# Routed products of the first sequence written by tile and fetched by token, gathers up to 24 tiles ahead, and a first attention that begins on half of the tokens

### What does this kernel compute?

```python
def attn(x):                                  # b = 2, l = 1024, dim = 128, h = 16 heads, d = 8
    q, k, v = x @ wq, x @ wk, x @ wv          # reshaped to b, l, h, d
    Q, K = relu(rope(q)), relu(rope(k))
    kv_cumsum = cumsum(einsum('blhd,blhm->blhdm', K, v), axis=1)
    k_cumsum = cumsum(K, axis=1)
    out = einsum('blhd,blhdm->blhm', Q, kv_cumsum) / (einsum('blhd,blhd->blh', Q, k_cumsum)[..., None] + EPS)
    return out.reshape(b, l, dim) @ wo

def ffn(x):
    scores = softmax(xf @ gate_w.T)
    _, sel = top_k(scores + expert_bias, 2)
    # each token, times its score, goes through its 2 chosen experts; the products are added by token
    ye = (silu(xe @ w1[e]) * (xe @ w3[e])) @ w2[e]
    ...

x = x + 0.5 * ffn(layernorm(x))
x = x + attn(layernorm(x))
x = x + 0.5 * ffn(layernorm(x))
```

### Which lines change?

The products of s = 0 and 2 (`WRITTEN`) are no longer scattered. ScalarE writes them to HBM by tile, four tiles to a plain DMA, six DMAs in all; once all are written, GpSimd fetches them straight into `back` by 16 indirect DMAs, one for each of 8 token blocks and each of its 2 experts, at row numbers (`slot_row`) that the routing works out. For s = 0 they are issued in groups of four after tiles 24, 25, 26 and 31, for s = 2 one after each of the tiles 24 to 39. The products of s = 1 and 3 are scattered as before, those of s = 1 from tile 32 on, two to a tile until they have caught up. `xs` has 24 buffers; gathers go ahead by up to 24 tiles, as far as the routing is done. The attention of sequence 0 combines and normalises its first half of the tokens first (from tile 33 of the run on); combines 2 and 3 and the second normalise stand between its first chunks. The four combines of sequence 1 stand ahead of the second run of tiles, and its attention begins at the first tile of it.

```diff
--- before.py
+++ after.py
@@ -38,8 +38,11 @@
 H, HD = 16, 8
 VW = HD + 1
 LN_EPS, DEN_EPS, THETA = 1e-5, 1e-6, 10000.0
-RING = 8
+RING = 24
 LEAD = 6
+WRITTEN = (0, 2)
+Y_PIECE = 4
+Y_PIECES = -(-NT // Y_PIECE)
 XT_RING = 3
 W_RING = 4
 PAIRS = TOPK * TB
@@ -95,16 +98,15 @@
 CHOOSE_A, CHOOSE_B, CHOOSE_C, PLACE_A, PLACE_B, PLACE_C, PLACE_D, PLACE_E = range(8)
 STAGES = ROUTE + PLACE_E + 1
 ALONE = (NORMALISE_2,)
-SECOND = 0
-AHEAD = 1
-BACK = 5
+FIRST_STEPS = ([NORMALISE, FIRST_CHUNK, HALVES, HALVES + 1, COMBINE + 2, HALVES + 2, HALVES + 3,
+                COMBINE + 3, NORMALISE + 1] + list(range(HALVES + 4, STAGES)))
 
 
 def plan():
 
 
     order = []
-    fetched, routed = 0, 0
+    fetched, routed, spread_to = 0, 0, 0
 
     def fetch(upto):
 
@@ -127,7 +129,31 @@
             else:
                 order.append(("stage", b, k))
 
-    def turns(r, beside):
+    def tiles_fetched(r, i):
+
+        if r == 0:
+            return min(i + LEAD + 1 + 2 * max(0, i) // 3, RUN)
+        if i < NT:
+            return min(2 * max(0, i) + LEAD + 1, RING + i)
+        return RUN
+
+    def products_spread(r, i):
+
+        if i == RUN:
+            return RUN
+        if r == 0:
+            return NT + 2 * max(0, i - NT - 8) if NT + 2 * (i - NT - 8) < i - 1 else i - 1
+        return max(NT, i - 1)
+
+    def spread(r, upto):
+
+        nonlocal spread_to
+        while spread_to < r * RUN + upto:
+            if spread_to // NT not in WRITTEN:
+                order.append(("spread", spread_to))
+            spread_to += 1
+
+    def turns(r, beside, moved):
         for i in range(-2, RUN + 1):
             order.append(("hidden", r, i - 1))
             for step in beside.get((i, 1), ()):
@@ -136,17 +162,18 @@
             for step in beside.get((i + 1, 0), ()):
                 step()
             order.append(("down", r, i))
-            fetch(min(r * RUN + i + LEAD + 1, (r + 1) * RUN))
-
-    def attention(b, k, beside, at):
-
-
-        for i in at:
-            for part in range(2):
-                if k < STAGES and (part == 0 or k != HALVES) and (part == 1 or k not in ALONE):
-                    beside[i, part] = [lambda k=k: stages(b, k, k + 1)]
-                    k += 1
-        return k
+            order.extend(moved.get(i, ()))
+            spread(r, products_spread(r, i))
+            fetch(r * RUN + tiles_fetched(r, i))
+
+    def place(steps, beside, slots):
+
+        steps = list(steps)
+        for i, part in slots:
+            if steps and (part == 0 or steps[0][1] != HALVES) and (part == 1 or steps[0][1] not in ALONE):
+                b, k = steps.pop(0)
+                beside[i, part] = [lambda b=b, k=k: stages(b, k, k + 1)]
+        return steps
 
     order += [("norm_stats", 0), ("normalise", 0, 0), ("gate",), ("normalise", 0, 1), ("tables",), ("norm_stats", 1)]
     order += [("logits", 0, 0), ("logits", 0, 1)]
@@ -159,23 +186,25 @@
     fetch(LEAD)
 
     beside = {(2 + k, 1): [lambda k=k: route(1, k)] for k in range(CHOOSE_B, PLACE_E + 1)}
-    k = attention(0, COMBINE, beside, range(NT + 1 + BACK, RUN + 1))
-    turns(0, beside)
-
-    begun = COMBINE
-    while k < STAGES:
-        stages(0, k, k + 1)
-        if k == NORMALISE_2B:
-            stages(1, COMBINE, COMBINE + AHEAD)
-            begun = COMBINE + AHEAD
-        k += 1
+    place([(0, COMBINE), (0, COMBINE + 1)], beside, [(NT + 6, 1), (NT + 8, 1)])
+    slots = [(i, part) for i in range(NT + 10, RUN + 1) for part in range(2)]
+    left = place([(0, k) for k in FIRST_STEPS], beside, slots)
+    moved = {i: [("fetch_back", 0, g)] for i, g in zip((NT + 1, NT + 2, NT + 3, NT + 8), range(GROUPS))}
+    turns(0, beside, moved)
+
+    for b, k in left:
+        stages(b, k, k + 1)
     fetch(RUN + LEAD)
+    stages(1, COMBINE, COMBINE + GROUPS)
 
     beside = {}
-    attention(1, begun, beside, range(SECOND, NT))
+    slots = [(i, part) for i in range(NT) for part in range(2)]
+    left = place([(1, k) for k in range(NORMALISE, STAGES)], beside, slots)
+    assert not left
+    moved = {NT + 1 + i: [("fetch_back_one", 2, i)] for i in range(PAIRS)}
     for g in range(GROUPS):
-        beside[NT + 1 + BACK + g, 1] = [lambda g=g: order.append(("combine", BATCH, g))]
-    turns(1, beside)
+        beside[NT + 11 + 4 * g - (g == GROUPS - 1), 1] = [lambda g=g: order.append(("combine", BATCH, g))]
+    turns(1, beside, moved)
     order.extend(("combine", BATCH + 1, g) for g in range(GROUPS))
     return order
 
@@ -208,6 +237,8 @@
     rows_scr, y_scr = ([nc.dram_tensor(f"{n}_scr{b}", [ROWS_ID + tiles * P, D], F32).ap() for b in range(BATCH)]
                        for n, tiles in (("rows", 1), ("y", NT)))
     rows_tok, y_tok = ([a[0:ROWS_ID].rearrange("(p r) d -> p (r d)", p=P) for a in scr] for scr in (rows_scr, y_scr))
+    y_slots = nc.dram_tensor("y_slots", [P * NT, D], F32).ap()
+    y_lanes = y_slots.rearrange("(p r) d -> p (r d)", p=P)
     TW = TOPK * D
     x_tok = x.rearrange("b (t p) d -> b p t d", p=P)
     out_tok = out.rearrange("b (t p) d -> b p t d", p=P)
@@ -289,6 +320,7 @@
         rows = sb("rows", [P, BATCH, TB, TOPK, D])
         back = sb("back", [P, BATCH, TB, TOPK, D])
         xs = sb("xs", [P, RING, D])
+        slot_row = sb("slot_row", [P, PAIRS], I32)
         silu = sb("silu", [P, 2, HC * P])
         hid = sb("hid", [P, 2, HC * P])
         xs_t = sb("xs_t", [P, XT_RING, P])
@@ -325,7 +357,7 @@
             logits_ok shifted_ok expo_ok picked_ok rank_ok
             expert_ok rows_ok xt_tr xt_ok up_w_pad up1_ok up3_ok silu_ok hid_ok
             y_ok ysb_ok qkv_ok roped_ok v_ok qk_ok q_tr qt_ok kv_ok sums_mm
-            times_ok parts_mm den_ok past_ok state_ok attn_ok attn_tr attnt_ok proj_ok x_ok own_v own_x summed_ok out_st v_ones minus_ok""".split()
+            times_ok parts_mm den_ok past_ok state_ok attn_ok attn_tr attnt_ok proj_ok x_ok own_v own_x summed_ok out_st v_ones slot_row_ok y_written minus_ok""".split()
         S = {n: sem(n) for n in names}
         xs_in = [sem(f"xs_in{i}") for i in range(RING)]
         w_in = [sem(f"w_in{i}") for i in range(W_RING)]
@@ -333,10 +365,18 @@
         x_in = [[sem(f"x_in{b}_{h}") for h in range(2)] for b in range(BATCH)]
         rows_out, y_out = ([sem(f"{n}{b}") for b in range(BATCH)] for n in ("rows_out", "y_out"))
 
-        stats_ok, aggr_ok, var_ok, rstd_ok, xn_ok, xnt_tr, xnt_ok = (
+        stats_ok, aggr_ok = ([[sem(f"{n}{b}_{norm}") for norm in range(3)] for b in range(BATCH)] for n in ("stats_ok", "aggr_ok"))
+        var_ok, rstd_ok, xn_ok, xnt_tr, xnt_ok = (
             [sem(f"{n}{b}") for b in range(BATCH)]
-            for n in ("stats_ok", "aggr_ok", "var_ok", "rstd_ok", "xn_ok", "xnt_tr", "xnt_ok"))
+            for n in ("var_ok", "rstd_ok", "xn_ok", "xnt_tr", "xnt_ok"))
+        y_fetched = [sem(f"y_fetched{i}") for i in range(GROUPS)]
         y_back = [[sem(f"y_back{b}_{i}") for i in range(GROUPS)] for b in range(BATCH)]
+
+        def back_in(s, i):
+
+            if s in WRITTEN:
+                return y_fetched[i], 16 * TG * TOPK * (WRITTEN.index(s) + 1)
+            return y_back[1][i], 16 * (s // BATCH + 1)
 
         FFN_1, ATTN, FFN_2 = range(3)
         HALF = TB // 2
@@ -395,14 +435,9 @@
                 for n in range(n0, n1):
                     load_weights(n)
 
-            at = [(s + 1) * NT + 4 + W_RING for s in range(BATCH)]
-            weights(0, at[0])
-            load_back(0)
-            weights(at[0], RUN)
+            weights(0, RUN)
             load_back(1)
-            weights(RUN, RUN + at[0])
-            load_back(2)
-            weights(RUN + at[0], 2 * RUN)
+            weights(RUN, 2 * RUN)
             store_out(0)
             load_back(3)
             store_out(1)
@@ -447,11 +482,15 @@
                 g.indirect_dma_start(y_scr[b], bass.IndirectOffsetOnAxis(ap=row_i[:, b, j:j + 1], axis=0),
                                      y_sb[:, b, j, :], None).then_inc(y_out[b], 16)
 
-            def turn(r, i):
-                if i >= 2:
-                    spread_y(r * RUN + i - 2)
-                if i == RUN:
-                    spread_y(r * RUN + RUN - 1)
+            def fetch_back(s, i):
+
+                if i == 0:
+                    g.wait_ge(S["y_written"], 16 * Y_PIECES * (WRITTEN.index(s) + 1))
+                t, k = divmod(i, TOPK)
+                at = k * TB + t
+                g.indirect_dma_start(back[:, 0, t, k, :], None, y_slots,
+                                     bass.IndirectOffsetOnAxis(ap=slot_row[:, at:at + 1], axis=0)
+                                     ).then_inc(y_fetched[t // TG], 16)
 
             def rope_sum(b, c):
                 n = b * TB + c
@@ -493,8 +532,13 @@
                         root(args[0], FFN_1, h)
                 elif what == "fetch":
                     fetch(*args)
-                elif what == "down":
-                    turn(*args)
+                elif what == "spread":
+                    spread_y(*args)
```

(45 more changed lines are left out.)

### What does the profiler show before the change?

The page is one execution under the profiler, slowest core; times in us unless marked ns, Lnnn a source line. Parts: engine busy times, 40 slices in busy tenths (PEclk is TensorE's granted clock), DMA queues, the critical chain, the costliest instruction groups (busy, mean ns, idle before and its releaser), DMA issues.

```text
span 389.4 us, 8183 instructions
## 1 busy us (share of the span) xinstructions
PE 317.6 (82%) x2281; PEld 283.6 (73%) x2281; DVE 219.5 (56%) x808; ACT 147.7 (38%) x435; POOL 241.0 (62%) x237
## 2 busy tenths in 40 slices
PE   2546999999787999998854799998896899898770
PEld 2445989998676888877743687887785799798760
DVE  6771783222192898975684658888749522521213
ACT  2462565443323323223651333232256354343320
POOL 3216677777786777782228386868664477777730
PEclk9999999999968999999975889999999999999985
DMA  7627787776661322223038423232335586976605
GB/s 211 132 108 207 209 257 249 208 218 187 194 228 60 101 69 85 76 85 90 20 130 287 134 67 89 64 90 66 103 108 168 185 238 189 314 209 189 192 33 162
DMA packets 44201, 58.52 MB, mean 150 GB/s; under 512 B 6776, under 2 KB 38016, under 8 KB 44160
## 3 DMA queue, kind: packets, MB, share of 16 engines
q1 hardware_dynamic: 36832, 41.22, 36.2%
q0 software_dynamic: 5888, 12.07, 9.9%
q10 hardware_dynamic: 1440, 4.72, 3.3%
HBM read 46.58 MB, written 11.40 MB: 149 GB/s over the span
## 4 chain that ended last, share of the span: by engine, by line
PE 39%; POOL 20%; DVE 15%; DMA 13%; issue 7%; ACT 4%; SPq 1%; ACTq 0%; POOLq 0%; DVEq 0%
PE bank L576 14%; PE bank L604 9%; POOL xs L439 7%; POOL kv L470 7%; PE bank L636 6%; DMA xs<-rows_scr,row_from 6%; POOL y_scr L447 6%; DMA y_scr<-y_sb,row_i 2%; DMA back<-y_scr 2%; PE bank L588 2%; DVE at_lane L1006 2%; PE bank L521 2%; PE bank L532 2%; DVE hid L1032 2%; DMA consts_sb<-consts 1%
## 5 line engine op out<-in xcount | busy, mean ns | idle before, releaser
L576 PE MATMUL bank<-xs_t,w_up 128*128 128x128 f32 x1104 | 150.6, 288 | 9.5 <-DVE hid L1032 5.5
L576 PEld LDWEIGHTS bank<-xs_t,w_up 128*128 128x128 f32 x1104 | 140.1, 202 | 17.5 <-DVE hid L1032 6.6
L447 POOL DMA_INDIRECT y_scr<-y_sb,row_i x92 | 91.3, 993 | 53.3 <-ACT y_sb L779 34.7
L439 POOL DMA_INDIRECT xs<-rows_scr,row_from x92 | 89.8, 976 | 48.0 <-issue 22.4
L1032 DVE TENSOR_TENSOR hid<-silu,bank 128x384 f32<-128x384 f32 x92 | 50.7, 551 | 93.4 <-PE bank L576 88.6
L604 PE MATMUL bank<-w_sb,hid 128*128 x552 | 82.1, 287 | 3.9 <-DVE own L1107 1.8
L604 PEld LDWEIGHTS bank<-w_sb,hid 128*128 128x128 f32 x552 | 72.0, 199 | 7.4 <-issue 5.8
L767 ACT ACTIVATE silu<-bank 128x384 f32<-128x384 f32 x92 | 45.1, 490 | 59.9 <-PE bank L576 56.8
L775 ACT ACTIVATE xs_t<-bank 128x128 f32<-128x128 f32 x92 | 25.3, 276 | 48.9 <-PE bank L588 48.8
L636 PE MATMUL bank<-kv,consts_sb 128*128 128x288 f32 x128 | 38.0, 420 | 3.9 <-POOL kv L470 3.6
L779 ACT ACTIVATE y_sb<-bank 128x128 f32<-128x128 f32 x92 | 25.5, 277 | 41.1 <-PE bank L604 39.8
(11 more groups left out here) (103 smaller groups left out, 295.6 us busy)
## 6 DMA issues: line engine op xcount, KB each, us to landing
w_up<-in_L_ffn_w_dram SPq DMA_DIRECT2D x184, 176.0 KB
rows_scr<-rows ACTq DMA_DIRECT2D x8, 512.0 KB, 3.9
back<-y_scr SPq DMA_DIRECT2D x14, 256.0 KB, 4.0
xs<-rows_scr,row_from POOLq DMA_INDIRECT x92
y_scr<-y_sb,row_i POOLq DMA_INDIRECT x92
x_sb<-in_L_attn_x_dram SPq DMA_DIRECT2D x4, 256.0 KB, 4.3
w_sb<-in_L_ffn_w_dram SPq DMA_DIRECT2D x2, 512.0 KB, 7.0
out_dram<-x_sb SPq DMA_DIRECT2D x8, 128.0 KB, 2.5
```

Source lines behind the costliest of these rows:

```text
L439: g.indirect_dma_start(xs[:, n % RING, :], None, rows_scr[b], bass.IndirectOffsetOnAxis(ap=row_from[:, b, j:j + 1], axis=0)).then_inc(xs_i ...
L447: g.indirect_dma_start(y_scr[b], bass.IndirectOffsetOnAxis(ap=row_i[:, b, j:j + 1], axis=0), y_sb[:, b, j, :], None).then_inc(y_out[b], 16)
L576: ins = pe.matmul(up_bank[:, c * P:(c + 1) * P], w_up[:, n % W_RING, w, c * P:(c + 1) * P], xs_t[:, n % XT_RING, :], start=True, stop=True)
```

### How long did it take before?

| | before |
|---|---|
| time, median of 3 runs | 389.07 us (386.22 to 389.16) |
| profiled execution: time, span | 391.23 us, 389.4 us |
| TensorE busy | 317.6 us, 82% |
| VectorE busy | 219.5 us, 56% |
| ScalarE busy | 147.7 us, 38% |
| GpSimd busy | 241.0 us, 62% |
| 92 gathers `xs<-rows_scr` | 89.8 us of GpSimd, 976 ns each |
| 92 scatters `y_scr<-y_sb` | 91.3 us of GpSimd, 993 ns each |
| chain that ended last | PE 39%, POOL 20%, DVE 15%, DMA 13%, issue 7% |

### What did the forecast say?

GpSimd's indirect DMA queue was taken to bound plain tiles, a dependency chain the attention, with a hole between. About 12 us earlier at the second half, 6 and 1 more, 7 given back: 380.5 us, range 372 to 389.

### Did it help?

The kernel now needs 6.3% more time.

The changed kernel takes 412.94 us (median, 410.77 to 414.43) against 388.22 us: a ratio of 1.063, 95% interval 1.058 to 1.068. It is slower by 25 us, where 8 us faster was forecast. The two profiled executions, from which all that follows is read, took 410.77 us and 391.23 us; their spans lie 19.5 us apart.

What follows compares the result with a forecast made beforehand.

Steps and rivals of the forecast that it cites:

- "+3 us" for the inserted steps: Inside sequence 0's attention, two combines and a normalise now stand between chunks, forecast to add 3 us.
- "-3 us" for lighter chunks: In sequence 0's attention, later chunks have one indirect DMA fewer, forecast to save 3 us.
- the gathers and scatters of GpSimd bound the plain tiles: First run's plain tiles: gather plus scatter cost 2.57 us, TensorE about 2.12; 11 tiles save 0.45 us each, 5 us.
- the first attention starts 9 us earlier: Sequence 0's attention: the hole after the last scatter and read back shrinks, so it starts 9 us earlier.
- the turn between the runs gets 3 us shorter: Between the two runs of tiles, weights no longer queue behind a read back, forecast to save 3 us.
- sequence 1's attention starts about 6 us earlier after its first tile: Second run of tiles: the combines precede it, so its attention starts about 6 us earlier after the first tile.
- its chunks save 1 us: Sequence 1's attention: later chunks lose their indirect DMAs, forecast to save 1 us more.
- GpSimd owes 62 indirect DMAs at the end: From the last sequence's first gather: 23 gathers, 16 fetches, 23 scatters, 79 us against 72 before; 7 us given back.
- The tail after it: After the last scatter, forecast near 367.5 us, the tail of 11 us stays, giving a span of 379 us.
- The way to slower that was named: Third products' combines wait on VectorE behind GpSimd's backlog, first half's gain is half as large: 393 us; slower 0.09.

### Why was the prediction wrong?

The main cause was not in the forecast at all. A chunk of the attention is issued in two halves, each in a slot between a tile's products: one slot lies between the up and the down product, the other ahead of the next up product. Three steps put one by one between the first chunks of sequence 0's attention shift the halves of the later chunks by one slot, so that each tile's down product comes right behind the half chunk that writes the other columns of its PSUM bank. TensorE then waits 1.3 us a chunk for VectorE to read them, and a chunk takes 7.97 us and not 6.5. With the first halves held to their old place between up and down product, and nothing else edited, the kernel went from 1.063 to 1.031 times the kernel before, which is half of the loss, 10.8 us of the span. The opposite run agrees: the kernel before, with only this order turned round, takes 1.042 times its time, and 11.8 us of that arise in the chunks. A third run agrees too: with the three steps moved ahead of the chunks the changed kernel takes 1.028 times.

The step of the forecast that failed most is its balance inside this attention, "+3 us" for the inserted steps and "-3 us" for lighter chunks. From the first chunk's reduction to the last it was 61.1 us after against 45.7 before, 15.4 us more. The last five distances between reductions, where nothing is inserted and only the halves are turned, make 7.0 of these (39.8 us against 32.9). The first two, where the inserted steps stand, make 8.5 (21.3 us against 12.8); TensorE waited there 1.3 us for the same read of its bank and 1.4 us for the rows of the second normalise. With the halves put right the first two took 23.1 us and the last five 31.4. So the steps cost 10 us there, an empty half slot among them, and not 3, and the lighter chunks saved 1.5 us and not 3.

The other steps of the forecast, in its order:

- That the gathers and scatters of GpSimd bound the plain tiles, so that 11 tiles save 0.45 us each, was wrong. VectorE took up the 24th tile at 90.08 us before and at 90.22 us after: TensorE did a tile every 2.12 us in both. GpSimd was busy without a pause, and both its scatters and its gathers fell behind by 0.45 us a tile: from the start of a gather to the copy of its transposed rows it took 9.3 us at the 9th tile and 4.1 us at the 25th. But the six tiles that the gathers had ahead lasted to the end of the plain tiles. From 42 to 98 us TensorE waited for a gather twice, 1.1 us in all. What GpSimd's backlog did delay was the last scatter, and with it the read back: there the chain that ended last follows GpSimd from 83.9 us on.
- That the first attention starts 9 us earlier was wrong: 1.2 us (first `rope_sum`, its first step on GpSimd, at 118.72 us against 119.94), a tile further on. Most scatters of the kernel before were issued while the tiles went by. The 16 fetches start only when all products are written, at 94.03 us, and take 1.26 us of GpSimd each. With the attention started on all tokens, these had landed at 120.08 us, where the four plain loads of the kernel before were issued from 102.9 to 104.3 us and landed within 3.6 to 5.2 us. Starting on half of the tokens hides part of this. Yet when the input of the first `rope_sum` was ready, at 115.7 us, GpSimd had a fetch and two scatters to finish ahead of it:

```profile
115.18 0.94 POOL L491 DMA_INDIRECT back<-y_slots,slot_row  x1 [0.30 <-issue]
116.43 1.00 POOL L482 DMA_INDIRECT y_scr<-y_sb,row_i  x1 [0.30 <-issue]
117.73 0.98 POOL L482 DMA_INDIRECT y_scr<-y_sb,row_i  x1 [0.30 <-issue]
118.72 0.74 POOL L499 TENSOR_TENSOR roped<-by_cos,by_sin 128x256 f32<-128x256 f32 x1
```

- That the turn between the runs gets 3 us shorter was wrong, and the forecast put nothing for the routing steps that stand alone there, five and not one. From VectorE's product of the last tile to the first gather of s = 2 it took 14.4 us (5.5 before), so that from the last reduction it was 31.4 us (29.2 before), though four tiles were left there and not six. From that gather to the first up product it took 11.4 us and not 6.4. The combines and normalises of sequence 1 now stand ahead of the tile on VectorE and TensorE, and their `rstd` on GpSimd stands behind six gathers:

```profile
227.16 0.94 POOL xs L474
228.11 0.03 issue
228.13 1.05 POOL rstd L460
229.21 0.38 DVE xn L964
...
229.72 1.14 PE bank L574 x4
...
232.19 2.48 PE bank L629 x12
```

- That sequence 1's attention starts about 6 us earlier after its first tile, and that its chunks save 1 us, was right in the first part: 7.2 us (11.3 us before, 4.1 after). The chunks themselves saved 0.2 us (45.2 us from the first reduction to the last, 45.4 before), and 1.5 us were saved from the first `rope_sum` to the first gather of s = 3. The 7.2 us were paid for by 5 us at the turn and by two tiles more that remain for the end.
- That GpSimd owes 62 indirect DMAs at the end, 79 us, where it owed 72 us, was right to a third of a microsecond: 319.76 to 398.44 us, 78.7 us, without a pause on GpSimd. (The 72 us before were 53 indirect DMAs, with 5.7 us near the end in which GpSimd waited for ScalarE's copies of the products.) The tail after it was 10.5 us for the 11 forecast. With the halves put right, s = 2 scattered and the old lead of the gathers it was 53 indirect DMAs in 72.4 us.
- The way to slower that was named (combines behind GpSimd's backlog, half of the first run's gain, 393 us) was not what happened: the first run gained nothing and lost 16.4 us up to the first gather of s = 2. In the second VectorE did wait for fetched products there, up to 4.1 us at once, but GpSimd issued without a pause to the last scatter and bound that stretch anyway.

What is left once the halves are right is 3.1%. Half of that, 1.5% (1.0 to 2.1), belongs to the first run of tiles: with all of the second run as in the kernel before the ratio was 1.015, and the last chunk of sequence 0 still came 9 us late. The rest is the second run. How the 1.5% divides among the late fetches, the steps between the chunks and the routing that stands alone was only read from the traces, not tried.

DMAs issued by GpSimd need it for their descriptors, those of SyncE and ScalarE don't, says the Trainium skill, page "DMA: Bandwidth & Descriptors", section "SWDGE vs HWDGE vs iDMA". The trace agrees: a fetch or a gather held GpSimd 0.96 us and a scatter 0.99 us, while SyncE needed 0.43 us to issue a plain read back of 256 KB. So trading scatters for fetches saves GpSimd only what their smaller number saves.

### What carries over to other kernels?

When two pipelines share an in-order engine and a PSUM bank, the slot of each step is part of the design: after inserting or dropping a step, compare which step now stands next to which, as the parity of an insertion can cost more than the work it moves. Work deferred from an engine's queue has to be counted where it lands: 23 scatters, most of them beside tiles, had all tokens back some 10 us earlier than 16 fetches that can only start after the last product. And before charging a busy queue to the path, look at the step that it feeds: here the tiles came every 2.12 us whether the queue was full or not, as long as the gathers' lead lasted.

### What did the runs show that was not expected?

One plain read back in the wrong place of SyncE's queue stopped TensorE for 18 us: with s = 2 scattered and the gathers of s = 3 in a burst, SyncE sat from 355 to 373.6 us before the read back, and the weights of the next tiles stood behind it. After this hole the twelve matmuls of the next up product took 2.90 us, against 1.34 us in the steady tiles. The changed kernel shows the same after its turn between the runs, with 2.48 us at 232.19 us. Its granted clock was 0.50 from 212 to 232 us, the lower of its two levels (1.2 GHz), with TensorE busy 4.0 of these 20 us, and 1.00 in the plain tiles (60 to 88 us, busy 27.8 of 28):

```profile
60.00:88.00 28.00, 27.78 (x245) 27.29 (x244) 6.95 (x13) 13.46 (x39) 20.51 (x22) 1.00 0.83 240
...
212.00:232.00 20.00, 4.01 (x26) 2.57 (x26) 14.31 (x65) 3.53 (x12) 8.79 (x9) 0.50 0.60 196
```

(Columns: stretch and its length, busy time of TensorE's matmuls, its weight loads, VectorE, ScalarE and GpSimd with their counts, granted clock, DMA share, GB/s.)
